# Image buffers of a convolution and wavelet kernel: from three whole-image buffers to six half-image blocks in a ring

### What is the reference?

```python
hx = implicit_filter(z, Xw1, ..., Xfreq, t, deltas)      # 256 taps for each of 64 channels
hy = implicit_filter(z, Yw1, ..., Yfreq, t, deltas)
k = einsum('ijk,imk->ijmk', hx, hy)[0]                   # an outer product for each channel
y = irfft2(rfft2(x, s=(512, 512)) * rfft2(k, s=(512, 512)) / 512)[..., :256, :256]
x = y + x * bias[:, None, None]

f1 = haar2d(x)
acc = 0
for i in range(2):
    f4 = einsum('bchw,oc->bohw', f1 * v[i], conv_w[i])
    acc = acc + sign(f4) * relu(abs(f4) - tau[i])
out = haar2d(acc, inverse=True) + x
```

### What was edited?

The image tile has six blocks of a half image of two channels (`[P, 6, 2, SIDE]`) instead of three buffers of two blocks each (`[P, 3, NBLK, 2, SIDE]`): the same bytes. An upper unit takes one block and a lower unit an adjoining pair, dealt in ring order (`img_slot`). `img_loads` works out for each unit how many loads started at its first block before it (for the semaphore's count) and which unit used its blocks last (`free_after`). A load is issued in the step of the unit after which its blocks come free: for an upper unit in the middle of its run six units ahead of its own step, for a lower one three, as before. The first six image loads are issued directly behind the constants, ahead of the wait for the filter taps and the first Toeplitz loads; before, two of them stood between these loads and a third behind them.

```diff
--- before.py
+++ after.py
@@ -26,6 +26,26 @@
     return u // (2 * UNITS), u // UNITS % 2, u % UNITS
 
 
+def img_slot(u):
+
+    _, h, cp = unit_place(u)
+    return 2 * (cp % 3) if h else (cp + 4) % 6
+
+
+def img_loads():
+
+    nth, free_after, loads, last_user = {}, {}, [0] * 6, [-1] * 6
+    for u in range(N_UNITS):
+        first = img_slot(u)
+        own = range(first, first + 1 + unit_place(u)[1])
+        free_after[u] = max(last_user[k] for k in own)
+        nth[u] = loads[first]
+        loads[first] += 1
+        for k in own:
+            last_user[k] = u
+    return nth, free_after
+
+
 def item_place(k):
 
     b, j = divmod(k, 2 * ITEMS)
@@ -82,6 +102,7 @@
     ALU = mybir.AluOpType
     ACT = mybir.ActivationFunctionType
     fwd_at, inv_at, item_at = schedule()
+    img_nth, img_free_after = img_loads()
 
     ctx = ExitStack()
     with ctx:
@@ -100,7 +121,7 @@
         v_sb = sb("v_sb", [P, 2 * ITEMS, 16])
         t_sb = sb("t_sb", [P, 2 * ITEMS, 16])
         bias_sb = sb("bias_sb", [P, CH])
-        img = sb("img", [P, 3, NBLK, 2, SIDE])
+        img = sb("img", [P, 6, 2, SIDE])
         toep_x = sb("toep_x", [P, 2, 2, SIDE])
         toep_y = sb("toep_y", [P, 2, 2, SIDE])
         rows = sb("rows", [P, 2, 2, NBLK, P])
@@ -140,7 +161,7 @@
         taps_stored = sem("taps_stored")
         tables_ready = sem("tables_ready")
         tau_ready = sem("tau_ready")
-        img_loaded = [sem(f"img_loaded{s}") for s in range(3)]
+        img_loaded = [sem(f"img_loaded{s}") for s in range(6)]
         x_loaded = [sem(f"x_loaded{s}") for s in range(2)]
         y_loaded = [sem(f"y_loaded{s}") for s in range(2)]
         kept = [sem(f"kept{s}") for s in range(2)]
@@ -193,6 +214,14 @@
             for dst, src in loads:
                 sp.dma_start(dst, src).then_inc(consts, 16)
 
+            def load_img(u):
+                b, h, cp = unit_place(u)
+                after(sp, conv_ready, img_free_after[u] + 1)
+                first = img_slot(u)
+                sp.dma_start(img[:, first:first + h + 1, :, :], x[b * UNITS + cp, :, 0:h + 1, :, :]).then_inc(img_loaded[first], 16)
+
+            for u in range(6):
+                load_img(u)
             sp.wait_ge(taps_ready, 1)
             sp.dma_start(taps_dram[:, :], taps).then_inc(taps_stored, 16)
             sp.wait_ge(taps_stored, 16)
@@ -207,11 +236,6 @@
                 low = 0 if h else P
                 sp.dma_start(toep_x[:, u % 2, :, low:SIDE], toeplitz_of(0, cp, low)).then_inc(x_loaded[u % 2], 16)
 
-            def load_img(u):
-                b, h, cp = unit_place(u)
-                after(sp, conv_ready, u - 2)
-                sp.dma_start(img[:, u % 3, 0:h + 1, :, :], x[b * UNITS + cp, :, 0:h + 1, :, :]).then_inc(img_loaded[u % 3], 16)
-
             def load_y(u):
                 _, _, cp = unit_place(u)
                 after(sp, conv_psum, u - 1)
@@ -231,18 +255,17 @@
                 sp.dma_start(out[v], done[:, v % RING, :, :]).then_inc(stored[v % RING], 16)
 
             for u in range(2):
-                load_img(u)
                 load_x(u)
                 load_y(u)
-            load_img(2)
             for step in range(STEPS):
                 if step + 1 in fwd_at and fwd_at[step + 1] + 2 < N_UNITS:
                     load_x(fwd_at[step + 1] + 2)
                 if step in fwd_at:
                     if fwd_at[step] + 2 < N_UNITS:
                         load_y(fwd_at[step] + 2)
-                    if fwd_at[step] + 3 < N_UNITS:
-                        load_img(fwd_at[step] + 3)
+                    for u in range(fwd_at[step] + 1, min(fwd_at[step] + 7, N_UNITS)):
+                        if img_free_after[u] == fwd_at[step]:
+                            load_img(u)
                     keep_conv(fwd_at[step])
                 if step - 2 in inv_at:
                     store(inv_at[step - 2])
@@ -270,7 +293,8 @@
 
             def conv_rows(u):
                 _, h, _ = unit_place(u)
-                pe.wait_ge(img_loaded[u % 3], 16 * (u // 3 + 1))
+                first = img_slot(u)
+                pe.wait_ge(img_loaded[first], 16 * (img_nth[u] + 1))
                 pe.wait_ge(x_loaded[u % 2], 16 * (u // 2 + 1))
                 after(pe, rows_ready, u)
                 near = toep_x[:, u % 2, :, SIDE - 1:P - 1:-1]
@@ -280,8 +304,8 @@
                         o = ps[:, B_ROWS, (c * NBLK + m) * P:(c * NBLK + m + 1) * P]
                         w = slice(m * P, (m + 1) * P)
                         if h:
-                            mm(o, img[:, u % 3, 0, c, w], far[:, c, :], start=True, stop=False, skip_group_check=True)
-                        last = mm(o, img[:, u % 3, h, c, w], near[:, c, :], start=h == 0, stop=True, skip_group_check=True)
+                            mm(o, img[:, first, c, w], far[:, c, :], start=True, stop=False, skip_group_check=True)
+                        last = mm(o, img[:, first + h, c, w], near[:, c, :], start=h == 0, stop=True, skip_group_check=True)
                 last.then_inc(rows_psum, 1)
 
             def conv_cols(u):
@@ -463,7 +487,7 @@
                 if u >= 2:
                     dve.wait_ge(kept[u % 2], 16 * (u // 2))
                 for c in range(2):
-                    last = V.scalar_tensor_tensor(conv[:, u % 2, c, :], img[:, u % 3, h, c, :], bias_sb[:, 2 * cp + c:2 * cp + c + 1],
+                    last = V.scalar_tensor_tensor(conv[:, u % 2, c, :], img[:, img_slot(u) + h, c, :], bias_sb[:, 2 * cp + c:2 * cp + c + 1],
                                                   ps[:, B_CONV, c * SIDE:(c + 1) * SIDE], ALU.mult, ALU.add)
                 last.then_inc(conv_ready, 1)
```

### What did one profiled run look like?

How to read it: one execution, slowest core, us unless ns; L and a number is a source line. 1 busy time by engine, 2 the same in 40 slices (tenths; PEclk the granted TensorE clock), 3 DMA queues, 4 the chain that set the end, 5 groups by cost and what they waited for, 6 DMA issues and landing times.

```text
span 2016.0 us, 41770 instructions
## 1 busy us (share of the span) xinstructions
PE 1887.8 (94%) x15888; PEld 1748.7 (87%) x15888; DVE 1234.1 (61%) x1586; ACT 1203.6 (60%) x1796; POOL 1211.9 (60%) x772
## 2 busy tenths in 40 slices
PE   5889999899999999999999999999999999977677
PEld 4779999899999999899999999899999999866655
DVE  2223555766655556866665655776674565688875
ACT  1233555666656566676755656666665665666754
POOL 0001555767655665876664566776673656699985
PEclk9999999899999999999999999999999999989989
DMA  5887776476787887466688878466678888423257
GB/s 171 236 248 223 215 211 198 124 213 218 216 288 237 247 239 238 152 214 209 221 262 259 243 241 241 152 212 213 219 237 274 248 234 249 154 74 105 95 174 234
DMA packets 288514, 425.18 MB, mean 211 GB/s; under 512 B 24896, under 2 KB 156352, under 8 KB 288320
## 3 DMA queue, kind: packets, MB, share of 16 engines
q1 hardware_dynamic: 288320, 422.51, 68.7%
HBM read 287.93 MB, written 134.48 MB: 210 GB/s over the span
## 4 chain that ended last, share of the span: by engine, by line
PE 79%; POOL 10%; DMA 7%; DVE 2%; ACT 1%; issue 1%; SPq 0%; ACTq 0%; DVEq 0%
PE ps L331 11%; PE ps L284 11%; PE ps L293 10%; PE ps L304 10%; PE ps L341 9%; PE ps L318 7%; PE ps L283 6%; PE ps L295 5%; PE ps L319 5%; DMA img<-in_x 4%; PE ps L349 4%; POOL mixed L531 4%; POOL turned L544 3%; DMA out<-done 2%; POOL coef L538 2%; DVE conv L466 1%
## 5 line engine op out<-in xcount | busy, mean ns | idle before, releaser
L531 POOL TENSOR_TENSOR mixed<-mixed,t_sb 128x1024 f32<-128x1024 f32 x256 | 496.5, 1939 | 353.8 <-ACT mixed L396 353.7
L544 POOL TENSOR_TENSOR turned<-coef,turned 128x512 fp32r<-128x512 f32 x256 | 400.3, 1564 | 437.3 <-ACT turned L405 437.3
L466 DVE SCALAR_TENSOR_TENSOR conv<-img,bias_sb,ps 128x256 f32<-128x256 f32 x512 | 223.3, 478 | 321.0 <-PE ps L295 320.8
L411 ACT CAST cols<-ps 128x512 fp32r<-128x512 f32 x256 | 149.8, 585 | 420.4 <-PE ps L341 419.8
L481 DVE SCALAR_TENSOR_TENSOR mixed<-mixed,signs 128x1024 f32<-128x1024 f32 x256 | 367.9, 1437 | 33.8 <-POOL mixed L531 33.5
L284 PE MATMUL ps<-toep_x,img 128*128 128x128 f32 x2048 | 339.0, 278 | 24.1 <-DMA img<-in_x 16.4
L331 PE MATMUL ps<-mix,spec 64*128 64x128 f32 x4096 | 300.7, 286 | 55.1 <-DVE mixed L474 52.0
L331 PEld LDWEIGHTS ps<-mix,spec 64*128 64x128 f32 x4096 | 252.4, 189 | 90.2 <-issue 52.2
L538 POOL TENSOR_TENSOR coef<-mixed 128x512 f32<-128x512 f32 x256 | 328.7, 1284 | 1.3 <-DVE mixed L481 1.3
L493 DVE TENSOR_TENSOR done<-ps,done 128x512 f32<-128x512 f32 x256 | 176.1, 688 | 247.5 <-PE ps L349 240.6
L341 PE MATMUL ps<-inv,turned 128*128 128x256 f32 x2048 | 308.4, 293 | 14.1 <-POOL turned L544 13.8
(11 more groups left out here) (34 smaller groups left out, 2209.9 us busy)
## 6 DMA issues: line engine op xcount, KB each, us to landing
toep_y<-taps_dram SPq DMA_DIRECT2D x256, 256.0 KB, 4.6
conv_dram<-conv SPq DMA_DIRECT2D x256, 256.0 KB, 5.0
img<-in_x SPq DMA_DIRECT2D x128, 512.0 KB, 5.6
done<-conv_dram SPq DMA_DIRECT2D x256, 256.0 KB, 4.7
out<-done SPq DMA_DIRECT2D x256, 256.0 KB, 4.6
img<-in_x SPq DMA_DIRECT2D x128, 256.0 KB, 4.1
toep_x<-taps_dram SPq DMA_DIRECT2D x128, 256.0 KB, 3.9
toep_x<-taps_dram SPq DMA_DIRECT2D x128, 128.0 KB, 3.3
```

The lines of the kernel that those rows point to most:

```text
L531: G.tensor_tensor(v, v, t_sb[:, h * ITEMS + q, :].unsqueeze(2).to_broadcast([P, 16, CH]), ALU.subtract).then_inc(diff_ready, 1)
L544: G.tensor_tensor(turned[:, v % 2, 1, :, :, :].rearrange("p c b (g r) -> p c (b g) r", r=2), coef[:, h, :, :, 2 * cp:2 * cp + 2, :].rearra ...
```

### What were the times without the change?

| | |
|---|---|
| median of 3 runs | 2019.08 us (2015.67 to 2023.19) |
| profiled execution: time, span | 2017.82 us, 2016.0 us |
| mean granted TensorE clock | 0.986 of full speed |
| TensorE matmul busy | 1887.8 us, 94% |
| VectorE, ScalarE, GpSimd busy | 1234.1, 1203.6, 1211.9 us (60 to 61%) |
| chain that ended last | PE 79%, POOL 10%, DMA 7% (DMA img<-in_x 4%), DVE 2% |
| DMA moved | 425.18 MB, 211 GB/s over the span |
| image load, 256 KB and 512 KB: issue to landing | 4.1 and 5.6 us (median) |
| toep_y load, 256 KB | 4.6 us |
| toep_x load, 256 KB and 128 KB | 3.9 and 3.3 us |
| store of the convolution, 256 KB | 5.0 us |

### What was expected?

The prediction took TensorE's waits for images in the first batch's upper units as the limit: -15.5 us of waits, -2 at the start, +4.5 given back, sum -13 us, giving 2006 us, range 1999 to 2015 us.

### Did it help?

Faster: a run takes 1.2% less time than it did.

The changed kernel took 1995.92 us (median; 1993.39 to 1997.78) against 2020.46 us for the kernel before beside it: ratio 0.988, 95% interval 0.9856 to 0.9904. The profiled execution had a span of 1992.6 us against 2016.0, so 23.4 us are to be found.

What follows compares the result with a forecast made beforehand.

Steps and rivals of the forecast that it cites:

- The round trip of the image loads: First batch's upper units, 34 to 150 us: each image load waits for a convolution; a round of 7.8 us serves two units.
- The worth of the image waits: First batch's upper units: TensorE's 15.5 us in 22 waits for images fall away with loads six units ahead.
- The give-back to the DMA engines: First batch's upper units: same bytes in less time, late Toeplitz loads and store stall TensorE; 4.5 us taken off the gain.
- The strongest rival: DMA engines are the true limit, waits move whole to Toeplitz loads, steady stretch bunches worse: 2022 us; no separate chance given.
- The step from upper to lower units: Where lower units follow upper ones: said only that lower units keep three images in flight; no gain counted.
- The start: Toeplitz load of 5.05 us from 23.18: 1 us earlier in issue, about 1 us quicker, together 2 us.
- Carried to the end: After the upper units: TensorE is busy 552.32 of 560 us, so the gain is kept and nothing added.

### Why was the prediction wrong?

The prediction had the direction and the main mechanism, and 2006 us with a range from 1999 to 2015; 1995.9 us lies below it. Two steps failed: the price of the image waits over the upper units, and the step from upper to lower units, put at nothing. It forecast 13 us less, and the two profiles differ by 23.4.

**The round trip of the image loads: right.** With three whole-image buffers the load of an image waited for the result three units back, and load, row product, column product and result made a round of 7.6 us as a rule for two units, some 3.8 us each. The main cause of the measured gain is that images are now loaded far enough ahead: with all images loaded three units ahead again, in the new buffers, the kernel took 2016.7 us (0.9991 of the kernel before); with the upper units alone three ahead 2011.9 us; with them four ahead 1995.7 us, as fast as the changed kernel with six (1995.9 us). A round of 7.6 us over three units is some 2.5 us for each, less than TensorE's own work, so one more image is enough.

**The worth of the image waits: undersized.** The prediction took 15.5 us of waits as all that there was to win over the upper units, and gave 4.5 us back to the DMA engines, a size for which it had no row: net 11 us. Measured were 16.2 us net, from 115.8 to 99.6 us for 30 units. A unit's own work was taken as 3.35 us from TensorE's busy time (43.75 us of 50, at 3.83 us for a unit); where nothing is late, it takes 3.09 us, as the changed kernel's chain of waits shows (start, length, what; L328 begins a unit's eight Haar passes):

```profile
41.56 0.89 PE ps L328 x8
42.45 0.89 PE ps L308 x8
43.34 0.43 PE ps L317 x2
...
44.65 0.89 PE ps L328 x8
```

The same eight row passes, which take 0.89 us here to the next instruction's start, ran 1.16 us behind a wait before the change: such a wait costs 0.27 us more than its listed length. In the instructions' start times of the kernel before, 0.10 us of it lie in the restart itself and 0.16 us in the last matmul's modelled tail, which the next one would overlap; both count as busy. For the 22 waits from 34 to 145 us that is an estimate of 5.9 us, hidden in busy time; with the 15.5 us listed it makes 21.4. The Trainium skill ("Perfetto Trace Analysis", section "Identifying the Most-Contended Engine") says that the busy share of matmuls is not a good measure of how close TensorE is to its limit, as they are pipelined. This trace agrees: 43.75 of 50 us looked like 6.25 us to win, while 50 us held 50 / 3.83 = 13 units of 3.09 us, 40.3 us of work.

**The give-back to the DMA engines: there, and larger than put down.** 30 units at 3.09 us would be 92.7 us; the changed kernel takes 99.6, so 6.9 us are still lost, against 23.1 before. The DMA engines carry 275 GB/s at a share of 0.94, and what is late now are the two Toeplitz tables, loaded two units ahead. The weight loads of the column product show it for the column table (changed kernel, 34 to 134 us: idle before them, times):

```profile
  DMA toep_y<-taps_dram: 3.4, 13
```

The row table is late more seldom. TensorE's waits before a row product that the trace gives only as an issue, without a releaser, are three in this stretch:

```profile
PE ps L308 <- issue: 1.6, 3, 0.9
```

Each ended 0.09 us after the landing of that unit's row table (at 49.47, 66.10 and 129.08 us). The caution was sound. The error was to set it against a gain that left out the hidden part: 23.1 - 6.9 = 16.2 us against the forecast 15.5 - 4.5 = 11. The strongest rival, that the waits move whole from the images to the Toeplitz tables and the kernel takes 2022 us, did not come: what is still lost is less than a third of what was lost before.

**The step from upper to lower units: missed.** The prediction said only that lower units keep three images in flight. But the first two lower units' blocks were last used by upper units five and four back, so their 512 KB loads now start two units and one unit earlier. Before, the first batch's step showed it (kernel before, 143 to 190 us: waits of TensorE; L283 is the row product that only lower units have):

```profile
PE ps L283 <- DMA img<-in_x: 3.9, 2, 2.4
```

The prediction counted the waits of one line in one stretch, and this wait stands on another line behind that stretch. The step gave 4.6 us in the first batch and 0.7, 0.6 and 0.5 us in the later ones, 6.4 us in all, where the forecast added nothing after the first batch's upper units. With the lower units alone loaded three ahead the kernel took 2000.7 us, 4.8 us more.

**A part of that is the clock.** In the profile of the kernel before, TensorE ran 3.4 us at half its clock right behind the late 512 KB load (windows as in the profile's table: us, busy PE, PEld, DVE, ACT, POOL; clock, DMA share, GB/s):

```profile
155.00:162.00 7.00, 4.57 (x35) 4.11 (x35) 1.11 (x3) 1.77 (x3) 0.00 (x0) 1.00 0.87 241
162.00:166.00 4.00, 4.00 (x20) 3.89 (x21) 0.00 (x0) 0.55 (x1) 0.00 (x0) 0.57 0.56 211
```

Half of 3.4 us is 1.7 us of the 4.6. The kernel with the new buffers but all loads three ahead had no such fall there and took 20.4 us instead of 23.2 for those four units, against 18.6 in the changed kernel. So in these traces the step is worth 1.8 to 4.6 us, by whether the clock falls and how late the load is. How often it fell in the runs of the kernel before that were only timed isn't known.

**The start: oversized.** 2 us were forecast, 1 for the earlier issue and 1 for a quicker Toeplitz load. The first result came 0.8 us sooner, and with the image loads put back behind the first tables it came 0.3 us later than in the changed kernel, with nothing left of it at unit 30. The load of 5.05 us was the second unit's, and all but nothing hung on it. The first unit's row passes ran at the slow pace of the start (2.06 us for eight instead of 0.89), and the second unit needs them and their copy done: in the kernel before that copy ended at 28.18 us, 0.04 us ahead of the second unit's table. What counted was the first unit's table, which by the trace's landing times came 0.68 us sooner, at 24.70 instead of 25.38 us: 0.30 by its earlier issue and 0.38 by a shorter load, each well under the 1 us forecast.

**Carried to the end: right.** Between units 34 and 94 the two traces differ by 0.02 us, and no gain is lost later: the first batch's 21.6 us arrive whole, and the three later steps add to them.

In sum, 13 us were forecast; 5.2 more came over the upper units, 6.4 from the steps to the lower units, and 1.2 less at the start: 23.4 us.

### What carries over to other kernels?

When a load waits for its buffer, work out the round (load, work, release) over the number of units that it spans: here one more buffer, four instead of three, gave all of it, and splitting whole-image buffers into halves made that buffer from the same bytes. Count the waits on a tile over the whole span and on every line that reads it, since a change of buffers acts wherever their turn comes, above all where the size of the loads changes. Price a wait on TensorE by the pace that an undisturbed unit reaches, not by busy time, which counts the restarts as work.

### What did the runs show of the hardware?

TensorE's granted clock fell from full to half (2.4 to 1.2 GHz) for 3.4 us right behind a wait for an image in three of the seven profiles of these kernels (the kernel before, upper units three ahead, lower units three ahead), and in each the wait was among the longest: 2.4, 2.9 and 2.8 us. In the four profiles whose longest image wait was 1.3 to 1.6 us it did not fall before 337 us. Nor does every long wait bring it: one of 2.7 us in the kernel before, ending at 54.7 us, was followed by none. Each of these three falls cost about 1.7 us beyond the wait itself. The wait need not be for an image: all seven profiles have a fall of 6.8 to 13.7 us that starts between 337 and 361 us. In the changed kernel it starts at 338.8 us, 1.2 us behind the end of this wait for VectorE, and lasts 10.2 us, as in the kernel before (waits of TensorE, 325 to 352 us, changed kernel):

```profile
PE ps L342 <- DVE coef L527: 3.0, 1, 3.0
```

All seven have more falls behind 1740 us. The Trainium skill ("TensorE: Matmul & The Clock Gate", section "What's actually happening") has the clock at just these two levels; the rows here agree, with a granted clock of 0.50 or 1.00 and nothing between in all seven traces.

The DMA engines of this core carried 275 GB/s over 50 us at a busy share of 0.94, and 337 GB/s over 3.4 us at 0.89: the busy share doesn't tell how much more they can move.
